# Mask matmuls in eight tiles, values in one run, inverse norms through ScalarE, and a new order of calls

## The edit

- The mask is added to the scores' banks by eight bf16 matmuls, each with 64 rows and 32 columns of the array, where it was two of 128x128. Each still has 512 columns.
- In TensorE's loop the four calls of `values` stand together; `values_in(.., 0)` and the two `hidden` calls stand ahead of them. Three of four `scores` calls stand together.
- The inverse root of the norms was a chain of nine VectorE instructions. It is now Ln, Exp and Square on ScalarE, and one Newton step on VectorE (three instructions there in all).
- The two rotary products of 512 columns are one VectorE instruction of 1024; GpSimd's `join` now reads the second one with its halves exchanged.
- ScalarE's tables are loaded by explicit calls, and the ring's banks and the calls on all engines are reordered.

```diff
 (TensorE, scores_open)
-                for c in range(0, HD, 512):
-                    mm(sc[:, c:c + 512], eye_b[:], mask_sb[:, 0 if n % NT == 0 else 1, :], True, False)
+                for w in range(WPT):
+                    for half in range(2):
+                        r, c = slice(D * half, D * half + D), D * half + (W if w else 0)
+                        mm(sc[W * w:W * w + W, 512 * half:512 * half + 512], eye_b[r, c:c + W],
+                           mask_sb[r, 0 if n % NT == 0 else 1, :], True, False)
 (TensorE, loop)
             for s in SLOTS:
-                transpose_qk(s - 2, 0, 1)
-                project(s - 1, 2)
+                causal_transpose(s - 2)
+                causal_scores(s - 1)
                 transpose_qk(s - 2, 1, 0)
                 transpose_qk(s - 2, 1, 1)
-                causal_out(s - 4)
                 project(s - 1, 3)
                 variance(s - 4)
-                causal_scores(s - 1)
-                causal_mix(s - 2)
                 scores_open(s - 2)
+                causal_out(s - 4)
                 scores(s - 2, 0)
                 scores(s - 2, 1)
+                scores(s - 2, 2)
+                causal_mix(s - 2)
                 spread(s - 4)
                 transpose_p(s - 3, 0)
-                scores(s - 2, 2)
+                values_in(s - 2, 0)
+                hidden(s - 4, "GATE")
                 transpose_p(s - 3, 1)
-                hidden(s - 4, "GATE")
+                hidden(s - 4, "VALUE")
                 scores(s - 2, 3)
                 values(s - 3, 0)
-                hidden(s - 4, "VALUE")
                 values(s - 3, 1)
                 values(s - 3, 2)
-                values_in(s - 2, 0)
                 values(s - 3, 3)
                 ffn_out(s - 4)
                 attend(s - 3, 0)
                 attend(s - 3, 1)
                 project(s, 0)
+                causal_project(s)
                 values_in(s - 2, 1)
-                causal_project(s)
                 project(s, 1)
+                transpose_qk(s - 1, 0, 0)
                 mean(s - 3)
-                transpose_qk(s - 1, 0, 0)
-                causal_transpose(s - 1)
+                transpose_qk(s - 1, 0, 1)
+                project(s, 2)
 (ScalarE, new functions)
+            def roots(n, i):
+                if not valid(n):
+                    return
+                if i == 0:
+                    act.wait_ge(norms_made.sem, norms_made.of(n, 1))
+                    nc.scalar.activation(norm_l[:], norm_v[:], ACT.Ln).then_inc(roots_made.sem, 1)
+                    return
+                act.wait_ge(roots_made.sem, roots_made.of(n, i))
+                if i == 1:
+                    nc.scalar.activation(norm_y[:], norm_l[:], ACT.Exp, scale=-0.5).then_inc(roots_made.sem, 1)
+                else:
+                    nc.scalar.activation(norm_a[:], norm_y[:], ACT.Square).then_inc(roots_made.sem, 1)
 (ScalarE, loop, the part around them)
             for s in SLOTS:
+                values_copy(s - 2, 0)
+                gelu(s - 4, 0)
+                gelu(s - 4, 1)
                 gelu(s - 4, 2)
-                warm_exp(s - 3)
-                values_copy(s - 2, 0)
+                probabilities_out(s - 3, 1)
+                exp_tables(s - 3)
+                first_weights_high(s, 1)
                 values_out(s - 3, 0)
+                roots(s - 1, 0)
+                roots(s - 1, 1)
                 values_out(s - 3, 1)
+                roots(s - 1, 2)
                 input_high(s)
                 exponentials(s - 2)
...
 (VectorE, rope)
-                nc.vector.tensor_tensor(t1[...], bank[...], tab[:, 0]..., ALU.mult)
-                turned_product(nc.vector, n, g, h, bank[:]).then_inc(roped.sem, 1)
+                nc.vector.tensor_tensor(t12[:, n % 2:3:2 - n % 2, g, h:h + 512].rearrange("p k (h d) -> p k h d", h=heads),
+                                        bank[:].rearrange("p (h d) -> p h d", h=heads).unsqueeze(1).to_broadcast(both),
+                                        rot[:, n // NT % 2, :, n % NT, g, :].unsqueeze(2).to_broadcast(both),
+                                        ALU.mult).then_inc(roped.sem, 1)
```

More of the change, by code:

```diff
@@ L33 @@
 A_SCALE = float(1.0 / np.sqrt(np.float32(C)))
-RSQRT_MAGIC = float(0x5F3759DF)
-CUBIC = float(np.sqrt(np.float32(0.375)))
-CHAIN = 9
+EXP_TABLES, GELU_TABLES, SILU_TABLES = "natural_log_exp_and_others", "gelu_and_others", "silu_and_others"
+CHAIN = 3
 NORMS = 2
@@ L58 @@
 DRAIN = 7
-SLOTS = range(-5, STEPS + DRAIN)
+SLOTS = range(-3, STEPS + DRAIN)
 WCH = 4
@@ L82 @@
 BANKS = 4
[L83 to L91, removed]
+BANK = {"Q": (3, 2,),
+        "K": (1, 0,),
+        "PT": (1, 0,),
+        "V": (2, 2,),
+        "GATE": (3,),
+        "VALUE": (1,),
+        "OUT": (1,),
+        "U": (2, 3,),
+        "A_QKV": (3,),
         "A_SCORES": (3,),
-        "A_PT": (3,),
-        "A_MIX": (2,),
-        "A_OUT": (0,),
+        "A_PT": (0,),
+        "A_MIX": (0,),
+        "A_OUT": (2,),
         "MEAN": (1,),
         "VAR": (2,),
-        "SPREAD": (1,),
-        "ATTN": (1,)}
+        "SPREAD": (3,),
+        "ATTN": (0,)}
 JOBS = []
 for s in SLOTS:
-    JOBS += [("Q", s - 2, 1),
+    JOBS += [("A_PT", s - 2, 0),
+             ("A_SCORES", s - 1, 0),
              ("K", s - 2, 0),
              ("K", s - 2, 1),
+             ("VAR", s - 4, 0),
              ("A_OUT", s - 4, 0),
-             ("VAR", s - 4, 0),
-             ("A_SCORES", s - 1, 0),
              ("A_MIX", s - 2, 0),
@@ L111 @@
              ("PT", s - 3, 0),
+             ("V", s - 2, 0),
+             ("GATE", s - 4, 0),
              ("PT", s - 3, 1),
-             ("GATE", s - 4, 0),
+             ("VALUE", s - 4, 0),
              ("U", s - 3, 0),
              ("U", s - 3, 1),
-             ("VALUE", s - 4, 0),
-             ("V", s - 2, 0),
              ("OUT", s - 4, 0),
              ("ATTN", s - 3, 0),
+             ("A_QKV", s, 0),
              ("V", s - 2, 1),
-             ("A_QKV", s, 0),
+             ("Q", s - 1, 0),
              ("MEAN", s - 3, 0),
-             ("Q", s - 1, 0),
-             ("A_PT", s - 1, 0)]
+             ("Q", s - 1, 1)]
 JOBS = [job for job in JOBS if (causal if job[0].startswith("A_") else valid)(job[1])]
@@ L181, in build @@
         xs_hi, xs_lo = sb("xs_hi", [P, NT, P], F32R), sb("xs_lo", [P, NT, P], F32R)
-        sq, t1, t2 = sb("sq", [P, 2, HD]), sb("t1", [P, 2, 2, HD]), sb("t2", [P, 2, HD])
+        sq, t12 = sb("sq", [P, 2, HD]), sb("t12", [P, 3, 2, HD])
+        t1, t2 = t12[:, 0:2], t12[:, 2]
         norm_r = sb("norm_r", [P, NORMS, 2 * H])
-        norm_v, norm_a, norm_p, norm_y, norm_z = (sb(f"norm_{k}", [P, 2 * H]) for k in "vapyz")
+        norm_v, norm_a, norm_p, norm_y, norm_l = (sb(f"norm_{k}", [P, 2 * H]) for k in "vapyl")
         qT, kT = sb("qT", [P, PAIRS, P]), sb("kT", [P, PAIRS, W + T])
@@ L197, in build @@
         gate = sb("gate", [P, NCH, P])
-        warm = sb("warm", [P, STEPS + 3])
         i_squares = pn[:].rearrange("p h k -> p (h k)")
@@ L231, in build @@
         v_ready, values_ready, gelu_made = signal("v_ready", 2), signal("values_ready", 2), signal("gelu_made", NCH)
+        roots_made = signal("roots_made", 3)
         roped, reduced, norms_made = signal("roped", 4), signal("reduced", 1), signal("norms_made", CHAIN)
@@ L319, in input_of @@
             return xs[:, n // NT % 2]
[L321 to L327, removed]
         block = ctx.enter_context(nc.Block())
@@ L432, in _ @@
             for s in SLOTS:
[L433 to L438, removed]
+                load_pieces(s + 3, 0)
+                load_pieces(s + 3, 1)
+                duplicate_values(s + 2, 1)
+                load_pieces(s + 3, 2)
+                load_pieces(s + 3, 3)
+                duplicate_values(s + 2, 0)
             for t in range(NT):
@@ L450, in _ @@
             nc.gpsimd.memset(avg[:], 1.0 / C).then_inc(s_avg, 1)
-            for z in (v2[:, 0], xs[:, :, 0:LEAD + 1], ls[:, 0:1], kT[:, :, 0:W], warm[:]):
+            for z in (v2[:, 0], xs[:, :, 0:LEAD + 1], ls[:, 0:1], kT[:, :, 0:W]):
                 last = nc.gpsimd.memset(z, 0.0)
@@ L494, in join @@
                 pool.wait_ge(roped.sem, roped.of(n, 2 * g + 2))
-                v = t1[:, n % 2, g, :]
-                nc.gpsimd.tensor_tensor(v, v, t2[:, g, :], ALU.add).then_inc(joined.sem, 1)
+                v = t1[:, n % 2, g, :].rearrange("p (h s d) -> p h s d", h=H, s=2)
+                turned = t2[:, g, :].rearrange("p (h s d) -> p h s d", h=H, s=2)[:, :, ::-1, :]
+                nc.gpsimd.tensor_tensor(v, v, turned, ALU.add).then_inc(joined.sem, 1)
             def normalise(n, g):
@@ L646, in gelu, with exp_tables, gelu_tables @@
                                      bias=vec_of(n, NCH + j, rows)).then_inc(gelu_made.sem, 1)
-            def warm_exp(n):
+            def exp_tables(n):
+                if valid(n) or causal(n):
+                    nc.scalar.preload_act_table_set(EXP_TABLES)
+            def gelu_tables(n):
```

(72 more changed lines are left out.)

## The program it belongs to

```python
def attn_layer(x, Wqkv, qs, ksc, Wo):
    q, k, v = split(x @ Wqkv)                       # 16 heads of 64 each
    q, k = l2norm(q) * qs, l2norm(k) * ksc
    q = q * cos * scale + rotate_half(q) * sin * scale
    k = k * cos * inv + rotate_half(k) * sin * inv
    return local_attention(q, k, v) @ Wo            # softmax over own and previous window of 32
def ffn_layer(x, g, bln, W1, b1, W2, b2):
    xn = (x - mu) / jnp.sqrt(var + 1e-05) * g + bln
    a, gate = jnp.split(xn @ W1 + b1, 2, -1)
    return a * jax.nn.gelu(gate, approximate=False) @ W2 + b2
for i in range(6):
    x = attn_layer(shift_tokens(x), ...) + x
    x = ffn_layer(shift_tokens(x), ...) + x
out = x0 + causal_attention(xn) * silu(x)
```

## Baseline

| what | value |
|---|---|
| time, median of 2 runs | 474.05 us (473.12 to 474.97) |
| profiled execution, its own time | 470.65 us |
| its span, slowest core | 468.8 us |
| busy share TensorE / VectorE / ScalarE / GpSimd | 92% / 83% / 73% / 68% |
| share of the chain that ended last, TensorE | 87% |
| VectorE, rotary products: mean of one, and count | 688 ns x96 and 681 ns x96 |
| VectorE, one small instruction of the norm chain (128x32) | 167 to 193 ns |
| ScalarE, table load, mean of one | 1283 ns |

### Its profile

One profiled execution on the slowest core, in us unless ns is written; L12 is line 12 of the kernel. 1 busy time (PEld: TensorE's weight loads), 2 busy tenths in 40 slices (PEclk: granted clock), 3 DMA queues, 4 the chain that ended last, 5 costly groups with the idle time before them and its releaser, 6 DMA issues.

```text
span 468.8 us, 19516 instructions; the slowest of 8 cores (462.2 to 468.8 us)
## 1 busy us (share of the span) xinstructions
PE 429.0 (92%) x8206; PEld 354.0 (76%) x8230; DVE 387.4 (83%) x859; ACT 340.2 (73%) x607; POOL 321.0 (68%) x204
## 2 busy tenths in 40 slices
PE   4465899999999999999999999999999999999974
PEld 4253688877878778888878888888888888887863
DVE  3668889997999898998898998989989999894434
ACT  2333578887888788787787887887878877777654
POOL 3786887795796696696696697678669658553200
PEclk9997999999999999999999999999999999999996
DMA  7724143254144144134144224234313311311200
GB/s 116 166 85 99 42 115 83 60 126 110 42 115 111 34 122 114 42 90 124 51 91 114 71 61 125 56 87 113 94 48 93 85 49 46 80 36 36 69 2 24
DMA packets 32327, 37.84 MB, mean 81 GB/s; under 512 B 5232, under 2 KB 23024, under 8 KB 32240
## 3 DMA queue, kind: packets, MB, share of 16 engines
q1 hardware_dynamic: 32240, 36.58, 30.8%
HBM read 18.21 MB, written 0.26 MB: 39 GB/s over the span
## 4 chain that ended last, share of the span: by engine, by line
PE 87%; DVE 4%; ACT 3%; issue 2%; DMA 2%; SPq 1%; POOL 1%; ACTq 0%; POOLq 0%; DVEq 0%
PE ring L1080 45%; PE pj L1080 16%; PE sc L1080 10%; PE ring L1113 9%; PE ring L1153 5%; DMA qsc_sb<-qsc_dram 2%; PE ring L1229 1%; DVE norm_v L823 1%; SPq L340 1%; ACT sq L576 1%; DVE t L325 0%; POOL w_lo L474 0%; DVE norm_v L833 0%; DVE t L811 0%; ACT L765 0%
## 5 line engine op out<-in xcount | busy, mean ns | idle before, releaser
L506 POOL TENSOR_TENSOR t<-t,norm_r 128x1024 f32<-128x1024 f32 x48 | 90.4, 1904 | 94.1 <-DVE norm_r L794 94.1
L496 POOL TENSOR_TENSOR t<-t 128x1024 f32<-128x1024 f32 x48 | 112.5, 2363 | 3.6 <-DVE t L325 3.3
L576 ACT ACTIVATE sq<-pj 128x512 f32<-128x512 f32 x96 | 57.4, 598 | 36.0 <-PE pj L1080 32.7
L811 DVE TENSOR_TENSOR t<-pj,rot 128x512 f32<-128x512 f32 x96 | 66.1, 688 | 20.2 <-ACT sq L576 19.0
L325 DVE TENSOR_TENSOR t<-pj,rot 128x512 f32<-128x512 f32 x96 | 65.3, 681 | 0.0
L1080 PEld LDWEIGHTS ring<-pT,v 64*64 64x64 f32 x2304 | 51.8, 134 | 17.1 <-issue 14.8
L1080 PE MATMUL ring<-pT,v 64*64 64x32 f32 x2304 | 60.1, 222 | 2.2 <-issue 2.0
L1080 PE MATMUL pj<-w_hi,xs_hi 128*128 128x512 f32 x96 | 46.7, 486 | 16.8 <-DVE xs_lo L953 13.6
L823 DVE TENSOR_REDUCE norm_v<-sq 128x32 f32<-128x2048 f32 x24 | 54.6, 2276 | 0.0
L516 POOL TENSOR_TENSOR pn<-e,den 128x1024 f32<-128x1024 f32 x24 | 45.7, 1905 | 12.1 <-DVE den L887 12.1
L1080 PE MATMUL ring<-pT,v_sb 64*64 64x32 f32 x768 | 51.2, 220 | 0.4 <-issue 0.4
(11 more groups left out here) (119 smaller groups left out, 953.6 us busy)
## 6 DMA issues: line engine op xcount, KB each, us to landing
v<-v_sb SPq DMA_DIRECT2D x96, 128.0 KB, 2.4
wst<-wqkv_dram SPq DMA_DIRECT2D x66, 128.0 KB, 2.7
v<-v_sb SPq DMA_DIRECT2D x84, 64.0 KB, 2.0
wo_sb<-wo_dram SPq DMA_DIRECT2D x24, 128.0 KB, 3.7
wf_sb<-wf_dram SPq DMA_DIRECT2D x18, 134.5 KB, 2.3
wf_sb<-wf_dram SPq DMA_DIRECT2D x6, 134.0 KB, 3.1
qsc_sb<-qsc_dram SPq DMA_DIRECT2D x6, 128.0 KB, 4.2
v<-wqkv_dram SPq DMA_DIRECT2D x6, 128.0 KB, 5.3
```

What stands on the lines that cost most here:

```text
L496: nc.gpsimd.tensor_tensor(v, v, t2[:, g, :], ALU.add).then_inc(joined.sem, 1)
L506: nc.gpsimd.tensor_tensor(v, v, norm_r[:, n % NORMS, g * H:g * H + H].unsqueeze(2).to_broadcast([P, H, D]), ALU.mult).then_inc(normed.sem, 1)
L576: nc.scalar.activation(sq[:, c // 2, h:h + 512], pj[c % 2][:], ACT.Square).then_inc(squared.sem, 1)
L811: nc.vector.tensor_tensor(t1[:, n % 2, g, h:h + 512].rearrange("p (h d) -> p h d", h=heads), bank[:].rearrange("p (h d) -> p h d", h=heads ...
```

## A guess before measuring

TensorE was taken to bound the steady part; mask and tile-border savings, less a wait for the keys' copy, gave 0.4 to 0.7 us for each of 24 steps, 10 to 17 us. Forecast 460 us, range 450 to 472 us.

## Timing with the edit

Run time went up by 8.1%.

The changed kernel took 516.56 us (median of 11 runs, 509.44 to 525.30), against 475.46 us for the kernel before on the same chips. The ratio is 1.0815, with a 95% interval of 1.0747 to 1.0882: 8% slower.

A forecast was written before the change was run, and what follows sets the result against it.

The forecast's parts named there:

- TensorE bounds the steady part, and only what it sheds counts: From 150 to 300 us TensorE is busy 147.86 of 150 us; VectorE, ScalarE and GpSimd have 10 to 23% slack.
- Two runs of small tiles and a mask in one pass save 0.4 to 0.7 us in each of 24 steps: On TensorE: mask 0.2 us less, six fewer tile borders 0.3 to 0.6 us, minus about 0.1 us of wait.
- the borders between small and large tiles: Leaving small tiles on TensorE costs about 0.1 us, entering perhaps as much; six fewer save 0.3 to 0.6 us.
- The keys' copy may take back part of the mask's gain: First scores already wait 0.4 us for the keys' copy; a shorter mask turns some gain into wait, say 0.1 us.
- Ln and Exp ahead of a copy of the attention values on ScalarE could make the kernel slower: Second values copy behind Ln and Exp: 0.8 us more stall per step would end near 480 us; slower, chance 0.07.

The follow-up runs named there:

- the queue's third order: Changed kernel with only SyncE's queue reordered: all four loads, then half 0, then half 1 of the values; 461.42 us in one execution at high clock.

## Afterwards

### Why the prediction was wrong

The prediction said 460 us, 3% faster; the kernel became 8% slower, 516.56 us. The main cause is one that the prediction did not speak of: the new order of SyncE's DMA queue. The attention's V comes in two halves, and the queue copies each one on to where TensorE reads it. In the new order the copies of the first half, and two sets of loads (weights among them), stand behind the copies of the second half, which is ready last. Put alone into the kernel before, that order made it 525.98 us, a ratio of 1.1092 (1.0972 to 1.1211). With all loads first, then the first half, then the second, and all else of the changed kernel left, one execution took 461.42 us, beside 471.14 to 474.10 us for the kernel before. With only one of the two delays put right there were 478.17 and 482.03 us (loads early, first half still behind the second), and by an estimate from single cores 478 to 482 us (first half early, loads still behind).

- *TensorE bounds the steady part, and only what it sheds counts.* This was the step that failed. It was read from a trace in which TensorE was busy 147.86 of 150 us, and it held for that order of work alone. The share of busy time says nothing of how much later a transfer may arrive. Between 150 and 300 us SyncE's queue waited 43.7 us for ScalarE's copies of V, where it had waited 4.3 us before; ScalarE waited 6.7 us for the weights' DMA, where it had waited for none; and TensorE stood 8.9 us ahead of the values matmuls. In one slot the queue issued its copies until 240.58 us, the DMA engines moved data until about 243.3 us, ScalarE's copy of V started at 243.87 us and TensorE's values at 245.37 us.
- *Two runs of small tiles and a mask in one pass save 0.4 to 0.7 us in each of 24 steps.* The sum came out near its lower end once the queue was in order; its terms were not measured one by one. The matmuls that spread the inverse deviation (ring<-eye,dev_r) come once per step, so their first and last start give the length of a step. On the slowest core before, after, and with the queue reordered in the changed kernel:

```profile
L1229 PE MATMUL ring<-eye,dev_r x24: 273/323/324, 67.5 to 453.5; 128*128 128x128 f32 x24
```

```profile
L1224 PE MATMUL ring<-eye,dev_r x24: 273/323/323, 69.4 to 494.9; 128*128 128x128 f32 x24
```

```profile
L1224 PE MATMUL ring<-eye,dev_r x24: 273/322/323, 66.7 to 441.9; 128*128 128x128 f32 x24
```

  Divided by 23 that is 16.78, 18.50 and 16.31 us a step; as the mean of the eight cores it is 16.71, 18.26 and 16.32. So the rest of the change gained 0.47 us on the slowest core and 0.39 on the mean, and the queue lost 2.19 and 1.94. With the mask and the rotary products alone in the kernel before, the mean step was 0.13 us shorter and the ratio of the times 0.9977 (0.9906 to 1.0048). The larger part of the gain thus comes from the rest: the order of calls, the banks and the norm chain, and perhaps the queue's third order. Which of these, and whether it is the borders between small and large tiles, stays open, so the 461.42 us of the reordered kernel, close to the 460 us forecast, do not confirm the terms of the sum.
- *The keys' copy may take back part of the mask's gain.* That wait, 3.8 us in nine slots before, is not among the changed kernel's waits.
- *Ln and Exp ahead of a copy of the attention values on ScalarE could make the kernel slower.* No such loss shows. With the queue reordered and these calls in place, the kernel is under the time before.
- *The order of calls on SyncE* had no term in the sum at all. Neither did the clock. The mean granted clock of the slowest core fell from 0.983 to 0.932. If only the levels 1 and 0.5 occur, that is 2 x (1 - 0.932) x 512.6 = 70 us at half speed in place of 2 x (1 - 0.983) x 468.8 = 16 us, and an estimate of the cost is at most half of the 54 us between them, 27 of the 44 us by which the span grew. The rest, 17 us or more, is waiting itself.

In the slot above TensorE was busy for 1.05 and 0.63 us of two windows of 2 us, from 242 to 246 us, and its granted clock was 0.50 from 246 to 250 us. The Trainium skill, "TensorE: Matmul & The Clock Gate", section "HAM oscillation — how this bites in real kernels", describes a kernel in which a wait for a DMA between bursts of matmuls throttles the clock, so that the next burst starts at half speed. By that page the stalls here should cost more than their length, and the trace agrees with these windows.

SyncE's queue waited 43.7 us for ScalarE's copies of V, ahead of loads that could have gone. The Trainium skill, "DMA: Bandwidth & Descriptors", section "Anatomy of one DMA — SWDGE (gpsimd) path", says that a DMA engine waits on no semaphore, and that any such wait is done by the issuing sequencer ahead of the dispatch. The trace agrees for SyncE's queue: the issues behind these waits came late.

### What to carry to other kernels

Read a queue of DMA issues as a program with waits: each transfer is as late as the latest wait ahead of it, plus about 0.6 us for each issue here. Sort such a queue by when its data are ready, not by what belongs together, and check each reordering of the producers against it. When a diff reorders every engine, look also at the queue that shows no busy time; an engine that is busy 147.86 of 150 us proves only that nothing is late now. And put a suspicious hunk alone into the old kernel as well as changing it in the new one: here the first gave 525.98 us and so showed that the queue's order needed no partner.

### What the runs showed of the hardware that was not expected

- An issue of these copies takes 0.54 to 0.60 us of SyncE's queue at the median of each of its three lines (single ones up to 2.2 us). Four of them in a row take 2.4 us (238.14 to 240.58 us), as long as one takes to land (2.4 us in the page of the kernel before for those of 128 KB).
- One fused rotary product of 1024 elements took 1222 ns on VectorE, where the two of 512 took 688 and 681 ns: 147 ns less each time, 96 times. With it and the new mask alone in the kernel before, the time was 471.03 us, ratio 0.9977 (0.9906 to 1.0048).
- Eight bf16 matmuls of 64x32 tiles and 512 columns let the next matmul start 0.22 us after the first of them, though each has a record of 387 ns.
- The profile's name for the end of a wait can be the wrong one where several are awaited: ScalarE's copy of V started at 243.87 us, the DMA engines had moved the last data at about 243.3 us, and the profile named "issue" there and TensorE in other slots.
